# Graph attention with folded projections: two heads side by side, one ring of five PSUM banks

### Which function is being tuned?

```python
q = (x @ Wq).reshape(h, n, d)
k = (x @ Wk).reshape(h, n, d)
v = (x @ Wv).reshape(h, n, d)
a = einsum('hnd,hmd->hnm', q, k) * d ** -0.5 + adj + adj
mask = adj == 0.0
a = where(mask, -1000000.0, a)
a = softmax(a, axis=-1)
a = where(mask, 0.0, a)
out = einsum('hnm,hmd->hnd', a, v)
out = out.transpose(1, 0, 2).reshape(n, h * d)
x = layernorm(x + out @ Wout)
```

### Which lines change?

- Items are now 4 pairs of heads x 4 pairs of blocks, 16 items. q and o are 512 columns wide (the rows of two heads), and one instruction does what two did. s, softmax and z are made for each head of the item, as before, 512 wide.
- M, q, s and z share one ring of five PSUM banks. Every result is a fill of two banks, numbered in TensorE's order; a fill waits for the evictions of the fills two and three before it. Where the two banks do not lie side by side, the eviction is two instructions. o has two banks of its own, the small products one.
- Subtraction of the maximum and exp write in place on the logit tile, of which there are ten (six before, with two tiles for probabilities).
- One staging tile carries x_t, x_n (of two heads each) and wv, one after the other; SyncE waits for the low cut of one before it loads the next. The cuts of wv on GpSimd come after all masks are joined, since the masks lie in wv_lo.
- The load of wq is issued by ScalarE's queue, and ScalarE runs one tiny exp ahead of its first copy. The adj loads come after all wk loads.
- The last pair's y goes into two banks of the ring.

```diff
-    ITEMS = H * CP
+    PAIRS = H // 2
+    ITEMS = PAIRS * CP
-    LOGITS = 6
-    RING = 2
+    LOGITS = 10
-    prob = [sb(f"prob{u}", [P, WIDE]) for u in range(RING)]
+    staging, wo_raw = sb("staging", [P, WIDE]), sb("wo_raw", [P, T, d])
+    masks = [wv_lo[:, c, :, :].rearrange("p t e -> p (t e)") for c in range(CP)]
-    ps_q, ps_s, ps_z = psum("ps_q", 2), psum("ps_s", 2), psum("ps_z", 2)
-    ps_om = psum("ps_om", 2)
+    ps = ctx.enter_context(nc.psum_tensor("ps_ring", [P, 5, BANK], F32))
+    ps_m = ctx.enter_context(nc.psum_tensor("ps_misc", [P, BANK], F32))
+    ps_o = ctx.enter_context(nc.psum_tensor("ps_o", [P, 2, BANK], F32))
+    def bank_of(f, half):
+        return sorted((2 * f % 5, (2 * f + 1) % 5))[half]
...
     @block.sync
+        for c in range(CP):
+            load_adj(c)
+        sp.wait_ge(xt_lo_ready, 1)
         load_xt(1)
+        sp.dma_start(acc[:, :, :], x_res).then_inc(res_in, 16)
+        load_wo(0)
+        sp.wait_ge(xt_lo_ready, 2)
+        load_wv(0)
         for c in range(1, CP):
+            sp.wait_ge(wv_lo_ready, c)
+            load_wv(c)
+        sp.wait_ge(wv_lo_ready, CP)
         load_xn(0)
+        load_wo(1)
+        for p in range(1, PAIRS):
+            sp.wait_ge(xn_lo_ready, p)
+            if p + 1 < PAIRS:
+                load_xt(p + 1)
+                if p > 1:
+                    load_wo(2 * p - 2)
+                    load_wo(2 * p - 1)
+                sp.wait_ge(xt_lo_ready, p + 2)
+                load_xn(p)
...
     @block.tensor
+        def claim(f, second):
+            if f - 2 + second > 0:
+                pe.wait_ge(evicted, f - 2 + second)
+        def stage_q(i, k):
+            p, c = divmod(i, CP)
+            f = fill("q", i, k)
+            claim(f, 0)
+            if p == 0:
+                pe.wait_ge(evicted, fill("m", c) + 1)
+            pe.wait_ge(xt_hi_ready, p + 1)
+            for at, t in enumerate(halves_of(f)):
+                if at:
+                    claim(f, 1)
+                for a in range(2):
+                    for e in range(T):
+                        pe.matmul(half_of(f, t), (m_hi, m_lo)[a][:, c, e, k * d + t * P:k * d + (t + 1) * P],
+                                  xt_cut(p, 0)[:, e, :], start=a == e == 0, stop=False)
...
+        for r in range(1, CP + 1):
+            stage_q(r, 0)
+            if r == CP:
+                count_masked()
+            stage_s(r - 1, 0)
+            stage_q(r, 1)
+            stage_s(r - 1, 1)
+        transpose_keymax(0, 0)
+        stage_s(CP, 0)
+        spread_maxes(0, 0)
+        stage_s(CP, 1)
+        transpose_keymax(0, 1)
+        stage_q(CP + 1, 0)
+        spread_maxes(0, 1)
+        stage_z(0, 0)
...
+        for g in range(CP + 2, ITEMS):
+            p, c = divmod(g, CP)
+            stage_q(g, 0)
+            if c == 0:
+                spread_maxes(p - 1, 1)
+            stage_o(g - O_LAG, 0)
+            if c == 0:
+                sum_probs(p - 2)
+            stage_q(g, 1)
+            stage_o(g - O_LAG, 1)
+            stage_s(g, 0)
+            if c == 0:
+                stage_y(p - 2, 0)
+            stage_s(g, 1)
+            if c == 0:
+                stage_y(p - 2, 1)
+            stage_z(g - Z_LAG, 0)
...
+            stage_z(g - Z_LAG, 1)
...
     @block.scalar
+        act.dma_start(wq_raw[:, :, :], wq_t).then_inc(wq_in, 16)
+        act.wait_ge(const_steps, 3)
+        act.activation(table_warm[:, :], ones[:, :], ACT.Exp)
...
+        for r in range(1, CP + 1):
+            cut_q(r, 0)
+            if r == 3:
+                cut_wv(1)
+            if r == 4:
+                cut_wv(3)
+            cut_q(r, 1)
+            if r == 1:
+                cut_xt(1)
+            if r == 2:
+                cut_wv(0)
+            if r == 3:
+                cut_wv(2)
+        cut_xn(0)
+        copy_maxes(0, 0)
+        exps(0, 0)
+        cut_p(0, 0)
...
     @block.gpsimd
         def cut_wv(c):
+            pool.wait_ge(masks_joined, 2 * CP - 1)
+            pool.wait_ge(bias_ready, c + 1)
             pool.wait_ge(wv_hi_ready, c + 1)
...
+        for c in range(CP):
+            join_masks(c)
+        cut_wo(0, 0)
+        cut_xt(1)
+        for c in range(CP):
+            cut_wv(c)
+        cut_xn(0)
+        shift(0, 0)
+        shift(0, 1)
...
     @block.vector
+        def add_last(s, h):
+            done = 2 * ST * LAST
+            dve.wait_ge(y_ps, 2 * LAST + s + 1)
+            dve.wait_ge(weight_ready, LAST + 1)
+            dve.wait_ge(y_added, done + 2 * s + 1 if h else done)
+            dve.scalar_tensor_tensor(acc[:, s, :], ps[:, s, h * d:(h + 1) * d], weight[:, h, s:s + 1],
+                                     acc[:, s, :], ALU.mult, ALU.add).then_inc(y_added, 1)
```

More of the change, by code:

```diff
@@ L83, in build_program @@
[L83 to L89, removed]
@@ L186, in o_of, with fill_numbers @@
[L186 to L206, removed]
+    def fill_numbers():
+        order = [("m", 0, 0), ("m", 1, 0), ("q", 0, 0), ("m", 2, 0), ("q", 0, 1), ("m", 3, 0)]
+        for r in range(1, CP + 1):
+            order += [("q", r, 0), ("s", r - 1, 0), ("q", r, 1), ("s", r - 1, 1)]
+        order += [("s", CP, 0), ("s", CP, 1), ("q", CP + 1, 0), ("z", 0, 0), ("q", CP + 1, 1), ("z", 0, 1)]
+        order += [("s", CP + 1, 0), ("s", CP + 1, 1), ("z", 1, 0), ("z", 1, 1)]
+        for g in range(CP + 2, ITEMS):
+            order += [("q", g, 0), ("q", g, 1), ("s", g, 0), ("s", g, 1), ("z", g - Z_LAG, 0), ("z", g - Z_LAG, 1)]
+        for i in range(BY_DVE, ITEMS):
+            order += [("z", i, 0), ("z", i, 1)]
+        return {name: at for at, name in enumerate(order)}
@@ new lines, in build_program, with fill, half_of, parts_of @@
+    FILLS = fill_numbers()
+    def fill(kind, i, j=0):
+        return FILLS[kind, i, j]
+    def bank_of(f, half):
+        return sorted((2 * f % 5, (2 * f + 1) % 5))[half]
+    def half_of(f, half):
+        return ps[:, bank_of(f, half), :]
+    def parts_of(f):
+        if bank_of(f, 1) == bank_of(f, 0) + 1:
+            return [(slice(0, 2), slice(bank_of(f, 0), bank_of(f, 0) + 2))]
+        return [(slice(half, half + 1), slice(bank_of(f, half), bank_of(f, half) + 1)) for half in range(2)]
@@ L211, in _, with load_xt, load_xn, load_wv @@
     def _(sp):
[L212 to L220, removed]
+        def load_xt(p):
+            sp.dma_start(staging[:, :], x_t[p]).then_inc(xt_in, 16)
+        def load_xn(p):
+            sp.dma_start(staging[:, :], x_n[p]).then_inc(xn_in, 16)
+        def load_wv(c):
+            sp.dma_start(staging[:, :], wv[c]).then_inc(wv_in, 16)
         def load_wo(h):
@@ new lines, in stage_s, with x_part, qk_part @@
+        def stage_s(i, h):
+            p = i // CP
+            f = fill("s", i, h)
+            def x_part(a, e, s):
+                return xt_cut(p, a)[:, e, h * R + s * P:h * R + (s + 1) * P]
+            def qk_part(b, e):
+                return qk_of(i)[b][:, h, e, :, :]
+            claim(f, 0)
+            pe.wait_ge(q_hi_ready, 2 * i + 2)
+            for at, s in enumerate(halves_of(f)):
+                if at:
+                    claim(f, 1)
+                for a in range(2):
+                    for e in range(T):
+                        pe.matmul(half_of(f, s), x_part(a, e, s), qk_part(0, e), start=a == e == 0, stop=False)
+            pe.wait_ge(evicted, fill("q", i, 1) + 1)
+            for s in halves_of(f):
+                for e in range(T):
+                    done = pe.matmul(half_of(f, s), x_part(0, e, s), qk_part(1, e), start=False, stop=e == T - 1)
+            done.then_inc(filled, 1)
@@ new lines, in stage_z, with x_part @@
+        def stage_z(i, h):
+            p = i // CP
+            f = fill("z", i, h)
+            def x_part(a, s, t):
+                return xn_cut(a)[:, h, s, t * P:(t + 1) * P]
+            claim(f, 0)
+            pe.wait_ge(xn_lo_ready, p + 1)
+            pe.wait_ge(p_hi_ready, tile_no(i, h) + 1)
+            for at, t in enumerate(halves_of(f)):
+                if at:
+                    claim(f, 1)
+                for a in range(2):
+                    for s in range(ST):
+                        pe.matmul(half_of(f, t), x_part(a, s, t), p_hi[h][:, s, :], start=a == s == 0, stop=False)
+            pe.wait_ge(p_lo_ready, tile_no(i, h) + 1)
+            for t in halves_of(f):
+                for s in range(ST):
+                    done = pe.matmul(half_of(f, t), x_part(0, s, t), p_lo[h][:, s, :], start=False, stop=s == ST - 1)
+            done.then_inc(filled, 1)
@@ new lines, in o_product, with stage_o @@
+        def o_product(i, k, t, a, b, e, **kw):
+            c = i % CP
+            return pe.matmul(ps_o[:, t, :], (wv_hi, wv_lo)[a][:, c, e, k * d + t * P:k * d + (t + 1) * P],
+                             z_of(i)[b][:, e, k, :, :], **kw)
+        def stage_o(i, k):
+            p, c = divmod(i, CP)
+            if p == 0:
+                pe.wait_ge(wv_lo_ready, c + 1)
+            elif c == k == 0:
```

(239 more changed lines are left out.)

868 lines of the change are left out of this document (366 added, 502 removed).

### What does the profiler show before the change?

How to read it: one execution, slowest core, us unless ns; L and a number is a source line. 1 busy time by engine, 2 the same in 40 slices (tenths; PEclk the granted TensorE clock), 3 DMA queues, 4 the chain that set the end, 5 groups by cost and what they waited for, 6 DMA issues and landing times.

```text
span 410.8 us, 7195 instructions; the slowest of 8 cores (407.6 to 410.8 us)
## 1 busy us (share of the span) xinstructions
PE 397.7 (97%) x2548; PEld 362.7 (88%) x2548; DVE 260.3 (63%) x275; ACT 166.2 (40%) x187; POOL 219.9 (54%) x131
## 2 busy tenths in 40 slices
PE   4999999999999999999999999999999999999994
PEld 4988989889999999989999899999999899989894
DVE  1678969966855566564566565555567555767863
ACT  3342336545353235524333433443334433445451
POOL 0498745898257630778047650686126570596450
PEclk9999999999999999999999999999999999999998
DMA  7910042030001000010000100100001000000000
GB/s 202 292 69 26 2 124 83 2 128 2 0 28 53 0 2 1 27 51 2 2 26 12 41 2 2 26 26 2 2 0 32 23 0 2 1 26 2 2 0 27
DMA packets 5938, 13.83 MB, mean 34 GB/s; under 512 B 656, under 2 KB 912, under 8 KB 5904
## 3 DMA queue, kind: packets, MB, share of 16 engines
q1 hardware_dynamic: 5904, 13.37, 10.3%
HBM read 13.11 MB, written 0.26 MB: 33 GB/s over the span
## 4 chain that ended last, share of the span: by engine, by line
PE 84%; issue 5%; ACT 3%; DVE 3%; POOL 2%; DMA 1%; DVEq 0%; ACTq 0%; POOLq 0%
PE ps_q L336 18%; PE ps_s L277 15%; PE ps_z L277 12%; PE ps_om L277 12%; PE ps_s L281 7%; PE ps_z L281 6%; PE ps_om L281 6%; PE ps_z L336 3%; PE ps_om L464 2%; POOL prob L686 2%; DMA prob<-wk_t 1%; ACT prob L562 1%; DVE prob L807 1%; PE ps_q L277 1%; ACT z_hi L575 1%
## 5 line engine op out<-in xcount | busy, mean ns | idle before, releaser
L768 DVE TENSOR_TENSOR qk_lo<-ps_q,qk_hi 128x1024 fp32r<-128x1024 f32 x28 | 34.3, 1223 | 79.7 <-ACT qk_hi L551 79.7
L686 POOL TENSOR_TENSOR prob<-logits,maxes 128x1024 f32<-128x1024 f32 x28 | 70.6, 2522 | 21.5 <-DVE p_lo L814 14.9
L703 POOL TENSOR_TENSOR p_sum<-p_sum,prob 128x512 f32<-128x512 f32 x48 | 68.9, 1435 | 7.4 <-ACT prob L562 3.8
L551 ACT ACTIVATE qk_hi<-ps_q 128x1024 fp32r<-128x1024 f32 x28 | 28.7, 1026 | 104.0 <-PE ps_q L336 104.0
L648 POOL TENSOR_TENSOR xn_lo<-xn_raw,xn_hi 128x512 fp32r<-128x512 f32 x8 | 10.8, 1346 | 103.1 <-ACT xn_hi L539 103.1
L814 DVE TENSOR_TENSOR p_lo<-prob,p_hi 128x1024 fp32r<-128x1024 f32 x32 | 46.8, 1463 | 7.9 <-ACT p_hi L568 7.9
L562 ACT ACTIVATE prob<-prob 128x1024 f32<-128x1024 f32 x32 | 33.8, 1056 | 33.3 <-POOL prob L686 22.5
L792 DVE TENSOR_TENSOR keymax<-keymax,logits 128x512 f32<-128x512 f32 x48 | 42.2, 880 | 6.7 <-DVE logits L778 4.2
L778 DVE TENSOR_TENSOR logits<-ps_s,bias 128x1024 f32<-128x1024 f32 x32 | 39.0, 1220 | 11.0 <-PE ps_s L281 10.9
L277 PE MATMUL ps_om<-z_hi,wv_hi 128*128 128x256 f32 x224 | 45.6, 285 | 0.0
L277 PE MATMUL ps_om<-z_hi,wv_lo 128*128 128x256 f32 x224 | 45.1, 283 | 0.0
(11 more groups left out here) (142 smaller groups left out, 732.9 us busy)
## 6 DMA issues: line engine op xcount, KB each, us to landing
xt_raw<-x_t SPq DMA_DIRECT2D x8, 256.0 KB, 3.4
bias<-adj_t SPq DMA_DIRECT2D x4, 512.0 KB, 9.2
xn_raw<-x_n SPq DMA_DIRECT2D x8, 256.0 KB, 2.7
staging<-wv SPq DMA_DIRECT2D x4, 512.0 KB, 4.4
wo_raw<-wout SPq DMA_DIRECT2D x8, 256.0 KB, 2.7
logits<-wk_t SPq DMA_DIRECT2D x2, 512.0 KB, 11.7
prob<-wk_t SPq DMA_DIRECT2D x2, 256.0 KB, 6.0
prob<-wk_t SPq DMA_DIRECT2D x1, 512.0 KB, 7.3
```

Of the source, the lines that this page charges most:

```text
L686: pool.tensor_tensor(prob[i % RING][:, :].rearrange("p (k q) -> p k q", q=R), logits[i % LOGITS][:, :].rearrange("p (k q) -> p k q", q=R), ...
L703: pool.tensor_tensor(total[:, :], total[:, :], prob[i % RING][:, s * BANK:(s + 1) * BANK], ALU.add).then_inc(summed, 1)
L768: dve.tensor_tensor(qk_lo[i % RING][:, :, :].rearrange("p t e -> p (t e)"), q_bank(i)[:, :], qk_hi[i % RING][:, :, :].rearrange("p t e -> ...
```

### How long did it take before?

| | before |
|---|---|
| time, median of 3 runs | 413.68 us (413.67 to 414.18) |
| span of the profiled execution, slowest core | 410.8 us (cores: 407.6 to 410.8) |
| granted TensorE clock, mean of each core | 0.991 to 0.999 |
| TensorE busy | 397.7 us (97%), 2548 matmuls |
| VectorE busy | 260.3 us (63%) |
| ScalarE busy | 166.2 us (40%) |
| GpSimd busy | 219.9 us (54%) |
| TensorE waits, all together | 7.1 us, of which 3.9 us ahead of the first product and 1.9 us at the very start |
| DMA, mean over the span | 34 GB/s; 303 GB/s from 6 to 20 us |

### What was predicted before the run?

The prediction took TensorE to bound the kernel and summed 413.7 - 9.6 (wide products) - 1.3 (table load) + 8.0 (staging chain) + 1.0 (end) + 0.7 (pair changes) = 412.5 us, range 406.5 to 417.5.

### Did it help?

Run time went up by 6.9%.

The changed kernel takes 442.19 us (median of 4 runs) against 413.68 us: a ratio of 1.0687, 95% interval 1.0672 to 1.0702. It is 28.5 us slower.

What follows compares the result with a forecast made beforehand.

Steps and rivals of the forecast that it cites:

- Wide products save 9.6 us: TensorE's q and o: two 256-column products (0.240 us) become one of 512 (0.2275 us), 768 times, 9.6 us less.
- The early table load saves 1.3 us: Kernel start: the 1.28 us table load ahead of ScalarE's first copy moves into the idle start, 1.3 us less.
- The staging chain costs 8 us in the filling phase: Filling phase: five staging-tile rounds of about 8.1 us put first probabilities near 90 us, TensorE's work ends about 81; 8 us added.
- Pair changes cost 0.7 us in all: Where pairs change: x_n's load and cut ahead of the first shift delay the next q copy, 0.7 us added in all.
- New waits between the pair changes: Steady rounds between pair changes: the forecast's sum held no term for new TensorE waits there.
- The end costs 1.0 us: Behind the last o: two heads hang instead of one, four additions for two and longer y passes, 1.0 us added.
- The strongest way to slower, 418 us: Staging chain costs the full 10 us, three pair changes wait 2 us more each: 418 us; slower given chance 0.38.

Runs made afterwards that it cites:

- the filled wait: Changed kernel with 14 more products of 512 columns ahead of the first z, into a bank of o not yet in use: 438.62 us, ratio 1.0641.

### Why was the prediction wrong?

It said 412.5 us, range 406.5 to 417.5, and more likely faster than slower; measured were 442.2 us.

**The main cause.** TensorE came to wait (30.1 us against 7.1), and it ran at half clock behind its longer waits, which cost it 9.5 us more. The largest share that an experiment isolates comes from this: VectorE's operations with two SBUF inputs stand still while a GpSimd operation runs, and in the new kernel GpSimd's two subtractions in a row (5.2 us) meet VectorE's joins (of the running row maxima, and of the sums of probabilities) just ahead of a product that needs what follows them. Those products are z, which is x^T times the probabilities, and the denominators, which are the sums of the probabilities. With GpSimd only held back by two waits, and nothing taken away, 11.3 of the 28.5 us came back; with its subtraction cut to 64 of 1024 columns, 20.8 us came back, and that includes GpSimd's own time in the filling phase. Softmax in place alone, in the old kernel, changed nothing (ratio 1.0002). The remaining 7.7 us no experiment removed; of the waits left then, the longest, of 3.3 us, is at the end.

**Wide products save 9.6 us: right.** A product of 512 columns still takes 0.2275 us, and with pauses and slow stretches taken off, the spacing of the starts adds up to 380.7 us against 389.6, a saving of 8.9 us.

**The early table load saves 1.3 us: not shown.** The load moved to 1.93 us, where it hides. The first product of M started at 6.5 us, against 9.6 before. But in other runs whose start had the same code it stood anywhere from 6.3 to 10.1 us, and 1.3 us cannot be read out of that.

**The staging chain costs 8 us in the filling phase, all of it as one wait for the first probabilities: right in sum by luck.** They were forecast near 90 us, with TensorE out of work at 81. The first z ran at 86.61 us, after a wait of 3.5 us, since the chain of loads and cuts started almost 4 us earlier than forecast. The half clock behind the wait, for which there was no term, cost 2.5 us more (5.25 us for a z that takes 2.75), and the waits for the second probabilities and the first o another 2.1 us. That is 8.1 us. With the chain shortened, by leaving most of wv's low part out, the transposition for the second pair came at 160.4 us instead of 162.6, and the kernel gained 2.9 us; with GpSimd's subtraction nearly left out it came at 156.0 us.

**Pair changes cost 0.7 us in all: this step failed most.** It counted only the cut of x_n, the copy of x that z needs, ahead of the subtraction of the maximum. At the two pair changes of the steady part TensorE waited 2.2 and 2.3 us for the denominators and 0.9 and 1.0 us for y (the output product), and its products at half clock cost 2.9 us more at each: 12.2 us in all, the largest miss of any term. The denominators were late because two joins that take 0.75 us together took 5.02 while GpSimd worked. With GpSimd held back the joins took 417 ns each on average instead of 1472, and these waits for the denominators were gone.

**New waits between the pair changes were put at nothing, without a reason: wrong.** The sum had no term for an operation of VectorE that takes longer than before. Five times in the run a pair of joins of the running maximum took over 4 us instead of 1.49, and z waited 5.5 us in all. The kernel before had a pair of 4.03 us too; it was in the mean of 880 ns on the page, and TensorE did not wait for it. That it was harmless because nothing stood close behind it, and because z had banks of its own, is argued and not shown.

**The end costs 1.0 us: too small.** The part after the last product did grow by 1.0 us. But four waits stand in the last pair, 6.9 us together (the fourth, of 0.7 us, is for the last denominators; 0.7 us of waits stood there before), and half clock costs 1.2 us behind the longest of them:

```profile
368.63 0.70 PE L376 MATMUL ps_o<-z_hi,wv_hi 128*128 128x512 f32 x2 [1.59 <-ACT z_hi L650]
...
375.83 1.02 PE L449 MATMUL ps_misc<-ones,p_sum 128*128 128x2 f32 x8 [1.27 <-ACT maxes L626]
...
382.97 0.55 PE L454 MATMUL ps_o<-wo_hi,qk_hi 128*128 128x256 f32 x1 [3.29 <-DVE qk_lo L973]
```

Once no q is left, o, the denominators and y follow each other with nothing between, and each waits for ScalarE or VectorE. No experiment took these waits away, so their cost is read from the trace and not tested.

**The strongest way to slower, 418 us,** named the right places (the filling phase with 10 us and the three pair changes with 2 us each). It had no term for a stretched VectorE operation and none for the clock, so the range missed as well.

What stays open: which share of the collisions the new order makes without the softmax in place; how much of the five waits ahead of z comes from the shared ring of banks, since no run gave z its own banks back; how much of the 20.8 us is GpSimd's time and how much its hold on VectorE; and what the waits at the end cost.

### What carries over to other kernels?

When two engines share a resource, a rewritten order must be checked for which of their operations now run at the same time, above all where a consumer stands close behind the slower one. Compare the mean of a group on the page of before with its least duration in the view of the tile: where they differ (880 against 691 ns here), the operation is already being held up at times, and slack may be all that hides it. In a kernel that TensorE fills to 97%, a new wait can cost about twice its length (here 2.5 us of half clock behind a wait of 3.5 us, 2.9 us behind one of 2.2 us), so a saving of 2% in the products is easily lost to a handful of them.

### What did the runs show of the hardware?

- An operation of VectorE with two SBUF inputs that meets a running GpSimd operation does not slow down, it stops: two joins of 0.75 us together took 5.02 us, two of 1.49 us together took 4.42, and the latter ended 0.55 us behind the end of one GpSimd operation each. Operations of 1024 columns with one input in PSUM took 1.21 to 1.23 us throughout. It also works the other way: GpSimd's second sum of a tile took 2084 ns on average against 1294 for the first, with VectorE's low cut of p started just ahead of it.
- Behind a wait of 3.5 us, a product of 512 columns took 0.43 us instead of 0.2275 for about 6 us; behind a wait of 2.2 us likewise. Behind lone waits of 1.07 us the granted clock stayed at 1.00. Two waits of 1.57 and 1.22 us 2.4 us apart were followed by y products at 0.21 us instead of 0.12. The Trainium skill, "TensorE: Matmul & The Clock Gate", section "What's actually happening", calls the lower clock the default, which activity releases; the filled wait agrees with it, since products whose results nobody reads kept the clock whole (1.00 against 0.65 from 83 to 92 us).
